# A graph kernel that loads each packed word of two window positions by itself instead of ten at a time

## The chip, the cores and the metric

The kernel runs on one core of a Trainium2 chip. The metric is the device time of one execution in microseconds (us); lower is better. The engines are named as in the profile: PE is TensorE (matmul), PEld its weight load, DVE is VectorE, ACT is ScalarE, POOL is GpSimd, SP is SyncE. An engine's name with a q behind it (DVEq) is its sequencer, the part that reads the instruction stream in order, does register arithmetic, waits on semaphores and hands work to the engine.

## The reference

A stack of four graph networks on one graph of 3125 nodes and 50000 edges, sorted by destination. All of them need sums over edges, which the kernel turns into products with a dense adjacency matrix that it builds first.

```python
edge_index = jnp.stack([src, dst])
h = jnp.maximum(_layernorm(x, axis=-1), 0.0)
x = x + _L0_gnn_ref(h, edge_index, ...)      # agg = segment_sum(x[src], dst), MLP of width 512
h = jnp.maximum(_layernorm(x, axis=-1), 0.0)
x = x + _L1_gnn_ref(h, edge_index, ...)      # three graph convolutions
h = jnp.maximum(_layernorm(x, axis=-1), 0.0)
x = x + _L2_gnn_ref(h, edge_index, ...)      # attention over the edges, twice
h = jnp.maximum(_layernorm(x, axis=-1), 0.0)
x = x + _L3_gnn_ref(h, edge_index, ...)      # two graph convolutions
```

The change lies wholly in the stage that builds the matrix: entry (s, d) is the number of edges from node s to node d.

## The kernel before

The matrix `A` lies in SBUF as 25 tiles of 128 sources (`TILES`), each 3200 columns wide, one column for a destination. The 50000 edges are cut into 400 chunks (`CHUNKS`) of 125. Since the edges are sorted by destination, the destinations of a chunk fall into a window of 20 neighbouring columns (`WIN`). A chunk passes through three engines:

- VectorE makes its one-hot rows. `hot(i, k)` compares an iota with the chunk's keys (line 1104, 125x500) and, once for every four chunks, with the low bits of four chunks' sources (line 1099, 125x512).
- TensorE multiplies the two (line 735), which leaves the chunk's counts, 128 x 500, in one of eight PSUM banks. ScalarE copies the banks of two chunks at a time into `counts` (line 580).
- VectorE adds the counts to a window of all 25 tiles of `A` at once (`add`, line 1133). Its first column is `lo`, the chunk's first destination, which differs from chunk to chunk, so the instruction's address comes out of a register.

The loop on VectorE runs 10 times over 40 chunks (`TURN`), written out in full inside a turn. For each chunk k it issues `hot` for chunk k + 4 (`AHEAD`) and then `add` for chunk k. `add` waits on `s_cnt` (ScalarE has copied the pair; line 1129 and 1131 prepare and hold this wait) and on `s_acc` (the addition before has ended, since windows overlap); the shift or mask that takes `lo` out of its word and the address are register instructions of line 1133. The order of the program is the order on each engine; the engines meet only in semaphores.

Two first destinations are packed into one 32-bit word: `base_pair` holds 200 words on one partition, the lower 12 bits for the even chunk and the rest for the odd one. `first_destinations(k)` reads words out of SBUF into registers of the VectorE sequencer (a TENSOR_LOAD, line 1122). Before, it is called at k = 0 and k = 20 and reads ten words, for twenty chunks. At the end of the stage two more such instructions read the single word `wide`, one on VectorE (line 1145) and one on TensorE (line 739); they choose a path for graphs whose chunks span more than 20 columns, which this graph doesn't need.

When the last addition is done (`s_acc` reaches `BUILT`), ScalarE starts to split the first features into two parts (line 608) and everything else of the program follows.

Of the kernel before, what the change touches and what calls it, by code (L numbers as in the profile page):

```python
# [11 lines left out]
ds = bass.ds  # L12
# [3 lines left out]
N = 3125  # L16
# [13 lines left out]
ROUNDS = -(-N // WIN)  # L30
FAR = 10000.0
TURN = 40
LOADED = 20
PAIR = 4096
BANKS = 8
HT_AT = TILES - 5
# [58 lines left out]
def build(nc, t, ctx):  # L95
# [10 lines left out]
    def take(cols, dt=F32, start=None):  # L106

        a = at[0] if start is None else start
        width = cols if dt in (F32, I32) else -(-cols // 2)
        at[0] = a + width  # L110
        assert at[0] <= ARENA, (at[0], ARENA)
        v = arena[:, a:a + width]
        return v if dt == F32 else v.bitcast(dt)
# [101 lines left out]
    base_pair = take(CHUNKS // 2, I32)[0:1]  # L215
# [501 lines left out]
    def _(pe):  # L717
# [11 lines left out]
        with pe.Fori(0, CHUNKS // TURN) as i:  # L729
# [7 lines left out]

        pe.wait_ge(s_keysb, 7)
        _, flags = nc.values_load_multi_w_load_instructions(
            wide, engines=[mybir.EngineType.PE], min_val=0, max_val=1,  # L740
            skip_runtime_bounds_check_because="a comparison's result")
# [244 lines left out]
    def _(dve):  # L986
# [119 lines left out]
        def hot(i, k):  # L1106

            b = k % HOTS
            if k % GROUP == 0:

                dve.wait_ge(s_out, i * TURN + TURN + k + GROUP - HOTS)
                hot_places(b, i * TURN + k)
            else:
                dve.wait_ge(s_out, i * TURN + TURN + k + 1 - HOTS)
            hot_keys(b, i * TURN + k).then_inc(s_hk, 1)
# [3 lines left out]
        with dve.Fori(0, CHUNKS // TURN) as i:  # L1119
            def first_destinations(k):  # L1120

                words = nc.values_load_multi_w_load_instructions(  # L1122
                    base_pair[:, ds(i * (TURN // 2) + k // 2, LOADED // 2)], engines=[mybir.EngineType.DVE], min_val=0,
                    max_val=N * PAIR, skip_runtime_bounds_check_because="two destinations, each a node: 0 to N - 1")[1]
                return [nc.s_assert_within(lo, 0, N - 1, skip_runtime_bounds_check_because="a node: 0 to N - 1")
                        for word in words for lo in (word & (PAIR - 1), word >> 12)]

            def add(k, lo):
                dve.wait_ge(s_cnt, i * (TURN // 2) + k // 2 + 1 + BANKS // 2)

                dve.wait_ge(s_acc, i * TURN + TURN + k)
                win = A[:, :, ds(lo, WIN)]
                dve.tensor_tensor(win, win, counts[:, k % BANKS, :].rearrange("p (t w) -> p t w", w=WIN),  # L1133
                                  ALU.add).then_inc(s_acc, 1)

            for k in range(TURN):

                if k % LOADED == 0:
                    lows = first_destinations(k)
                hot(i, k + AHEAD)  # L1140
                add(k, lows[k % LOADED])
        dve.wait_ge(s_acc, BUILT - 1)
        dve.wait_ge(s_hk, CHUNKS + AHEAD)

# [1 line left out]
            wide, engines=[mybir.EngineType.DVE], min_val=0, max_val=1,  # L1146
            skip_runtime_bounds_check_because="a comparison's result")
# [376 lines left out]
```

## Time and profile before

| | |
|---|---|
| median of 3 runs | 1662.06 us (1660.86 to 1662.37) |
| the profiled execution, its own time | 1665.3 us |
| its span, first to last instruction | 1663.2 us |
| PE busy over the span | 1404.7 us (84%) |
| DVE busy | 1056.5 us (64%) |
| ACT busy | 673.1 us (40%) |
| the building loop, first addition to the end of the last | 46.2 to 369.0 us |

The profile is taken from one execution, on its own clock; its own time is a little above the median of the other runs, and the span leaves out what lies before the first and behind the last instruction. "Busy" counts what an engine does, not what its sequencer does: a register load shows as idle time of the engine whenever the engine has nothing else queued. Such idle time is put down to "issue" in the view of waits. Successive VectorE instructions may overlap slightly in the records (the second starts before the first has ended).

### The profile page before, as it was taken

Reading aid. Unit: us, or ns where it says so; the run is one execution under the profiler, and the core shown is the slowest. Engines: PE = TensorE matmul, PEld = TensorE weight load, DVE = VectorE, ACT = ScalarE, POOL = GpSimd, SP = SyncE. Lnnn points to the kernel's source line nnn. Section 1 sums busy time; section 2 is a strip of 40 time slices with the busy share of each in tenths; the row PEclk is TensorE's granted clock in tenths of the full one; section 3 lists DMA queues with packets and bytes.
Section 4 is the critical chain, followed back from the end, with each engine's and each line's share of the span. In section 5 each row is a group of like instructions: output and inputs, shape, how many; then the busy total and the mean of one; then the engine's idle time right before and its main releaser. Section 6 shows DMA issues by size and latency. Waiting matters only on the chain.

```text
span 1663.2 us, 26657 instructions
## 1 busy us (share of the span) xinstructions
PE 1404.7 (84%) x6514; PEld 799.2 (48%) x6514; DVE 1056.5 (64%) x3430; ACT 673.1 (40%) x1263; POOL 67.0 (4%) x60
## 2 busy tenths in 40 slices
PE   1676776768999869797969999999899999969797
PEld 1111111116677547575745555555555555547575
DVE  7788888881344433333446888788688887863423
ACT  6666656667777540101023433354254333530100
POOL 4000000000111110000001000000000000010000
PEclk9999999999999989898979999999999999979899
DMA  2000000004333274001031322224022223290010
GB/s 48 1 0 0 0 0 0 0 20 135 119 115 117 81 316 195 0 0 40 1 93 38 86 74 75 75 62 124 0 73 72 78 75 81 114 364 17 0 56 23
DMA packets 106733, 115.10 MB, mean 69 GB/s; under 512 B 10503, under 2 KB 105510, under 8 KB 105766
## 3 DMA queue, kind: packets, MB, share of 16 engines
q1 hardware_dynamic: 106662, 114.31, 21.4%
q8 instruction: 25, 0.41, 0.1%
q14 instruction: 46, 0.38, 0.1%
HBM read 68.45 MB, written 45.84 MB: 69 GB/s over the span
## 4 chain that ended last, share of the span: by engine, by line
PE 73%; DVE 8%; ACT 8%; issue 6%; DVEq 4%; DMA 1%; SPq 0%; POOL 0%; ACTq 0%; POOLq 0%
PE psum L779 25%; PE psum L917 16%; PE psum L927 15%; PE psum L735 7%; ACT arena L580 4%; DVEq L1122 3%; PE psum L820 2%; DVE arena L1104 2%; PE psum L855 2%; PE psum L809 2%; PE psum L797 1%; PE psum L898 1%; ACT arena L640 1%; ACT arena L627 1%; DMA arena<-in_L_gnn_b 1%
## 5 line engine op out<-in xcount | busy, mean ns | idle before, releaser
L779 PE MATMUL psum<-adjacency,arena 128*128 (+1 forms) x3000 | 446.2, 306 | 39.4 <-ACT arena L612 14.4
L779 PEld LDWEIGHTS psum<-adjacency,arena 128*128 128x128 f16 x3000 | 294.4, 100 | 172.8 <-issue 45.9
L735 PE MATMUL psum<-arena 125*128 125x500 f16 x400 | 228.9, 606 | 110.3 <-DVE arena L1104 103.8
L917 PE MATMUL psum<-arena 128*128 (+1 forms) x800 | 320.0, 501 | 1.5 <-ACT arena L686 1.5
L927 PE MATMUL psum<-adjacency,arena 128*128 128x400 f32 x800 | 315.5, 503 | 3.4 <-DVE adjacency L1405 3.4
L580 ACT ACTIVATE arena<-psum 128x1000 f16<-128x1000 f32 x200 | 200.5, 1003 | 122.2 <-PE psum L735 122.2
L1405 DVE CUSTOM_DVE_ANT_0 adjacency<-adjacency 128x400 f32<-128x400 f32 x400 | 225.3, 573 | 16.6 <-ACT adjacency L701 6.8
L701 ACT ACTIVATE adjacency<-adjacency,arena 128x400 f32<-128x400 f32 x400 | 209.4, 614 | 52.7 <-DVE arena L1422 52.7
L1398 DVE CUSTOM_DVE_ANT_0 adjacency<-adjacency,psum 128x400 f32<-128x400 f16 x400 | 225.8, 567 | 7.2 <-PE psum L917 4.5
L927 PEld LDWEIGHTS psum<-adjacency,arena 128*128 128x128 f32 x800 | 152.1, 191 | 123.1 <-DVE adjacency L1405 6.2
L917 PEld LDWEIGHTS psum<-arena 128*128 128x128 f32 x800 | 147.5, 189 | 110.5 <-issue 2.9
L735 PEld LDWEIGHTS psum<-arena 125*128 125x128 f16 x400 | 45.4, 113 | 293.7 <-ACT arena L580 113.9
L1133 DVE TENSOR_TENSOR adjacency<-adjacency,arena 128x500 f16 x400 | 167.8, 419 | 6.9 <-ACT arena L580 6.9
L1104 DVE TENSOR_SCALAR arena<-arena 125x500 f16<-125x500 f16 x404 | 139.4, 346 | 0.0
L608 ACT ACTIVATE arena<-arena 128x640 f16<-128x640 f32 x30 | 23.8, 804 | 231.6 <-DVE arena L1349 229.3
L640 ACT ACTIVATE arena<-psum 128x512 f16<-128x512 f32 (+1 forms) x175 | 95.8, 554 | 50.6 <-PE psum L820 48.2
L703 ACT ACTIVATE adjacency<-psum 128x400 f32 x16 | 8.1, 503 | 261.4 <-PE psum L927 261.4
L1298 DVE TENSOR_SCALAR arena<-psum 128x320 f32<-128x320 f32 x50 | 24.6, 492 | 137.7 <-PE psum L779 136.0
L1308 DVE TENSOR_TENSOR arena<-psum,arena 128x640 f32<-128x640 f32 x25 | 20.6, 825 | 95.0 <-PE psum L855 95.0
L820 PE MATMUL psum<-arena,adjacency 128*128 128x128 f16 x625 | 66.1, 228 | 10.4 <-ACT arena L640 10.0
L1099 DVE TENSOR_TENSOR arena<-arena 125x512 f16<-125x512 f16 x101 | 42.5, 420 | 47.6 <-issue 45.8
L820 PEld LDWEIGHTS psum<-arena,adjacency 128*128 (+1 forms) x625 | 49.7, 101 | 30.9 <-issue 11.4
(155 smaller groups left out, 932.3 us busy)
## 6 DMA issues: line engine op xcount, KB each, us to landing
adjacency<-adjacency_by_dst SPq DMA_DIRECT2D x80, 500.0 KB, 3.7
adjacency_by_src<-adjacency SPq DMA_DIRECT2D x1, 20000.0 KB, 51.1
adjacency_by_dst<-arena SPq DMA_DIRECT2D x150, 128.0 KB, 1.7
adjacency<-adjacency_by_src SPq DMA_DIRECT2D x2, 8000.0 KB, 23.0
x_after_l<-arena SPq DMA_DIRECT2D x10, 320.0 KB, 5.3
arena<-x_after_l SPq DMA_DIRECT2D x10, 320.0 KB, 4.8
arena<-in_x SPq DMA_DIRECT2D x8, 320.0 KB
adjacency<-adjacency_by_src SPq DMA_DIRECT2D x1, 2400.0 KB, 10.4
```

The source lines that it names most:

```text
L580: act.activation(counts[:, b:b + 2, :], psum[:, b:b + 2, 0:KEYS], ACT.Copy).then_inc(s_cnt, 1)
L640: act.activation(stage[n % STAGES][:, 0:k * P], psum[:, 2 + n % 2, 0:k * P], ACT.Copy, accum_out=deg_parts[:, ds(c * BT + q, 1), st // 4:s ...
L701: act.activation(Z[b][:, j, :], Z[b][:, j, :], ACT.Exp, bias=neg_top[:, ds(c, 1)]).then_inc(s_e, 1)
L735: pe.matmul(psum[:, k % BANKS, 0:KEYS], hot_slo[:, k % HOTS // GROUP, :, k % GROUP], hot_key[:, k % HOTS, :], start=True, stop=True).then_ ...
L779: last = pe.matmul(psum[:, bank, 0:HALF], parts[:, k, tt, :], A[:, tt, ds(c * BW + h * HALF, HALF)], start=start, stop=stop)
L820: last = pe.matmul(psum[:, 2 + n % 2, j * P:(j + 1) * P], A[:, st + j, ds((c * BT + q) * P, P)], ident16, start=True, stop=True)
L917: pe.matmul(psum[:, j % SBANKS, 0:SW], HT[:, j * P:(j + 1) * P], HT[:, ds(c * SW, SW)], start=True, stop=True).then_inc(s_s, 1)
L927: pe.matmul(psum[:, 5 + b, 0:SW], H[:, j, :], Z[b][:, j, :], start=(j == 0), stop=(j == TILES - 1))\
L1104: return dve.tensor_scalar(hot_key[:, b, :], iota16[0:EC, :], keyT[:, ds(chunk, 1)], None, ALU.is_equal)
L1133: dve.tensor_tensor(win, win, counts[:, k % BANKS, :].rearrange("p (t w) -> p t w", w=WIN), ALU.add).then_inc(s_acc, 1)
L1398: dve.tensor_tensor_reduce(Z[b][:, j, :], mask[:, j % (2 * SBANKS), :], psum[:, j % SBANKS, 0:SW], 1.0, 0.0, ALU.mult, ALU.max, rowmax[:, ...
L1405: dve.tensor_tensor_reduce(Z[b][:, j, :], Z[b][:, j, :], Ab[b][:, j, :], 1.0, 0.0, ALU.mult, ALU.add, rowsum[:, b, j:j + 1]).then_inc(s_p, 1)
```

## The change

`first_destinations(k)` is called for every even k and reads one word, in place of ten words at k = 0 and k = 20. The word's two halves are unpacked for chunks k and k + 1 as before. Nothing else is edited; `LOADED` goes.

```diff
--- before.py
+++ after.py
@@ -30,7 +30,6 @@
 ROUNDS = -(-N // WIN)
 FAR = 10000.0
 TURN = 40
-LOADED = 20
 PAIR = 4096
 BANKS = 8
 HT_AT = TILES - 5
@@ -1119,11 +1118,11 @@
         with dve.Fori(0, CHUNKS // TURN) as i:
             def first_destinations(k):
 
-                words = nc.values_load_multi_w_load_instructions(
-                    base_pair[:, ds(i * (TURN // 2) + k // 2, LOADED // 2)], engines=[mybir.EngineType.DVE], min_val=0,
-                    max_val=N * PAIR, skip_runtime_bounds_check_because="two destinations, each a node: 0 to N - 1")[1]
+                word = nc.values_load_multi_w_load_instructions(
+                    base_pair[:, ds(i * (TURN // 2) + k // 2, 1)], engines=[mybir.EngineType.DVE], min_val=0,
+                    max_val=N * PAIR, skip_runtime_bounds_check_because="two destinations, each a node: 0 to N - 1")[1][0]
                 return [nc.s_assert_within(lo, 0, N - 1, skip_runtime_bounds_check_because="a node: 0 to N - 1")
-                        for word in words for lo in (word & (PAIR - 1), word >> 12)]
+                        for lo in (word & (PAIR - 1), word >> 12)]
 
             def add(k, lo):
                 dve.wait_ge(s_cnt, i * (TURN // 2) + k // 2 + 1 + BANKS // 2)
@@ -1135,10 +1134,10 @@
 
             for k in range(TURN):
 
-                if k % LOADED == 0:
+                if k % 2 == 0:
                     lows = first_destinations(k)
                 hot(i, k + AHEAD)
-                add(k, lows[k % LOADED])
+                add(k, lows[k % 2])
         dve.wait_ge(s_acc, BUILT - 1)
         dve.wait_ge(s_hk, CHUNKS + AHEAD)
```

Lines behind the removed constant stand one lower: 1122 becomes 1121, 1133 becomes 1132, and so on.

The order of VectorE's instructions, first at chunk 4 of a turn, where `hot` begins with the four chunks' comparison of line 1099. Each piece begins with the addition of chunk 3 and ends with that of chunk 4 (`arena` holds the small tiles, `adjacency` is `A`; ISA and REGISTER_ALU rows are register work of the sequencer; what stands in brackets are semaphores). Before:

```order
L1133 TENSOR_TENSOR adjacency<-adjacency,arena 128x25x20
L1111 REGISTER_ALU
L1099 ISA [waits chunk_product_ready]
L1099 TENSOR_TENSOR arena<-arena 125x512
L1104 ISA
L1104 TENSOR_SCALAR arena<-arena 125x500
L1129 REGISTER_ALU
L1133 REGISTER_ALU [waits chunk_added,chunk_pair_counts_ready]
L1133 ISA
L1133 TENSOR_TENSOR adjacency<-adjacency,arena 128x25x20
```

And with the change:

```order
L1132 TENSOR_TENSOR adjacency<-adjacency,arena 128x25x20
L1121 ISA
L1121 TENSOR_LOAD arena
L1110 REGISTER_ALU
L1098 ISA [waits chunk_product_ready]
L1098 TENSOR_TENSOR arena<-arena 125x512
L1103 ISA
L1103 TENSOR_SCALAR arena<-arena 125x500
L1128 REGISTER_ALU
L1132 REGISTER_ALU [waits chunk_added,chunk_pair_counts_ready]
L1132 ISA
L1132 TENSOR_TENSOR adjacency<-adjacency,arena 128x25x20
```

An address row and a register load now stand between the addition of chunk 3 and everything that belongs to `hot` for chunk 8. Chunks 0 and 20 have these two rows before and after; there only the number of words differs, ten before and one now.

The second place is chunk 6 of a turn, where `hot` has only the line of the keys; the pieces run from the addition of chunk 5 to that of chunk 6. Before:

```order
L1133 TENSOR_TENSOR adjacency<-adjacency,arena 128x25x20
L1104 ISA [waits chunk_product_ready]
L1104 TENSOR_SCALAR arena<-arena 125x500
L1129 REGISTER_ALU
L1131 REGISTER_ALU [waits chunk_pair_counts_ready]
L1133 REGISTER_ALU [waits chunk_added]
L1133 ISA
L1133 TENSOR_TENSOR adjacency<-adjacency,arena 128x25x20
```

And with the change:

```order
L1132 TENSOR_TENSOR adjacency<-adjacency,arena 128x25x20
L1121 ISA
L1121 TENSOR_LOAD arena
L1103 ISA [waits chunk_product_ready]
L1103 TENSOR_SCALAR arena<-arena 125x500
L1128 REGISTER_ALU
L1130 REGISTER_ALU [waits chunk_pair_counts_ready]
L1132 REGISTER_ALU [waits chunk_added]
L1132 ISA
L1132 TENSOR_TENSOR adjacency<-adjacency,arena 128x25x20
```

Again the two rows stand ahead of the comparison. Over a turn the loads grow from 2 to 20, on VectorE alone; the rows of the other engines are the same but for the line numbers.

## Rows read from the trace of the kernel before

**Rows 1.** The page's first line: span and instructions of the profiled execution.

```profile
span 1663.2 us, 26657 instructions
```

**Rows 2.** The stretch of the loop: length; busy PE, PEld, DVE, ACT, POOL; clock; DMA share; GB/s.

```profile
46.10:369.00 322.90, 226.41 (x395) 44.75 (x395) 277.02 (x898) 199.36 (x199) 0.00 (x0) 1.00 0.00 0
```

**Rows 3.** Who VectorE waited for from 46 to 369 us: total us, times, longest.

```profile
DVE arena L1099 <- issue: 45.8, 19, 2.7
DVE adjacency L1133 <- ACT arena L580: 6.9, 1, 6.9
```

**Rows 4.** Register loads by line: count, ns min/median/max, first and last start.

```profile
L1122 DVEq TENSOR_LOAD <-arena x20: 2281/2284/2545, 35.8 to 352.6; - x20
...
L1145 DVEq TENSOR_LOAD <-arena x1: 316/316/316, 369.0 to 369.0; - x1
...
L739 PEldq TENSOR_LOAD <-arena x1: 482/482/482, 366.2 to 366.2; - x1
```

**Rows 5.** Line 1122 alone from 75 to 79 us, same columns as above.

```profile
L1122 DVEq TENSOR_LOAD <-arena x1: 2283/2283/2283, 75.8 to 75.8; - x1
```

**Rows 6.** VectorE in order of time, 59 to 79 us: start, duration, instruction, [idle before].

```profile
59.03 0.42 DVE L1133 TENSOR_TENSOR adjacency<-adjacency,arena 128x500 f16 x1
61.68 0.42 DVE L1099 TENSOR_TENSOR arena<-arena 125x512 f16<-125x512 f16 x1 [2.23 <-issue]
...
62.28 0.42 DVE L1133 TENSOR_TENSOR adjacency<-adjacency,arena 128x500 f16 x1
...
62.87 0.42 DVE L1133 TENSOR_TENSOR adjacency<-adjacency,arena 128x500 f16 x1
...
63.51 0.42 DVE L1133 TENSOR_TENSOR adjacency<-adjacency,arena 128x500 f16 x1
...
64.10 0.42 DVE L1133 TENSOR_TENSOR adjacency<-adjacency,arena 128x500 f16 x1
...
65.03 0.41 DVE L1133 TENSOR_TENSOR adjacency<-adjacency,arena 128x500 f16 x1
...
78.33 0.43 DVE L1099 TENSOR_TENSOR arena<-arena 125x512 f16<-125x512 f16 x1 [2.68 <-issue]
```

**Rows 7.** The chain of waits from 58 to 63 us: start, duration, holder.

```profile
58.30 0.03 issue
58.33 0.05 DVEq L1133
...
58.62 0.04 DVEq L1131
...
59.15 2.31 DVEq L1122
61.45 0.03 issue
...
61.57 0.06 DVEq L1099
...
61.76 0.07 issue
61.83 0.04 DVEq L1129
61.87 0.05 issue
...
61.99 0.04 DVEq L1133
```

**Rows 8.** All engines in order of time at the loop's first and last addition.

```profile
46.17 0.42 DVE L1133 TENSOR_TENSOR adjacency<-adjacency,arena 128x500 f16 x1 [6.90 <-ACT arena L580]
...
368.59 0.42 DVE L1133 TENSOR_TENSOR adjacency<-adjacency,arena 128x500 f16 x1
...
369.66 1.36 ACT L608 ACTIVATE arena<-arena 128x640 f16<-128x640 f32 x2 [2.03 <-DVEq L1177]
```


## Prediction

> **What bounds the kernel now.** I read the stretches first. The loop that builds the matrix runs from 46.17 us, the first addition, to 369.01 us, the end of the last [rows 8]. In that stretch of 322.9 us VectorE shows 277.0 us of busy time, TensorE 226.4, ScalarE 199.4, and the DMA share is 0.00 [rows 2]; so VectorE is the fullest engine, and no transfer takes part. The view of waits then tells what the rest of VectorE's time is: 45.8 us in 19 waits put down to "issue", each ahead of line 1099, and one wait of 6.9 us for ScalarE at the very start [rows 3]. It waits for TensorE or ScalarE at no other place. So TensorE and ScalarE deliver in time, and VectorE with its sequencer sets the pace of this stage. Behind the last addition ScalarE starts at 369.66, having idled for a VectorE semaphore [rows 8]; all of the rest follows from there. A microsecond more in the loop is a microsecond more in the span of 1663.2 us [rows 1].
>
> What are the 19 idle stretches? The lines' own rows answer: line 1122 is a register load, 20 of them, 2284 ns in the median for ten words [rows 4]. The chain of waits shows one from inside: the load holds the chain from 59.15 for 2.31 us, and only then come the register rows of the next comparison [rows 7]. The sequencer works in order, and nothing that stands behind the load is handed to the engine before the load has ended, not even the comparison of line 1099, which doesn't need the word. In time order: addition at 59.03, next instruction at 61.68, 2.23 us idle [rows 6].
>
> **What one load costs, by the number of its words.** The trace has a load of a single word on this same sequencer, line 1145: 316 ns [rows 4]. Ten words cost 2284, so each further word costs (2284 - 316) / 9 = 219 ns and what comes once per load is 97 ns. 200 words in 20 loads: 45.7 us. The same 200 words in 200 loads of 316 ns: 63.2 us. The sequencer gets 17.5 us more of load time; what matters is how much of either lies beside other work.
>
> The single-word load of line 1145 started with VectorE idle, while the new ones start beside a running addition. Does that lengthen them? At the turn of the loop, 75.8 us, the load takes 2283 ns [rows 5] and VectorE idles 2.68 us, longer than the load [rows 6]: it began with the engine empty. At 59.15 it began beside an addition, with 2.23 us of idle time for a load of 2.31 [rows 6, 7]. Half of the 20 loads are of either sort, and the median over all lies 3 ns above the smallest [rows 4]. Running engine or not, the load takes the same, and it does not wait for the engine to finish. I take 0.316 us. Bounds from the nearest rows: below, 228 ns, a tenth of the ten-word load, if nothing comes once per load; above, 482 ns, the single-word load on TensorE's sequencer, and 577 ns, if the 261 ns by which the first load of line 1122 (2545) exceeds the median [rows 4] came with every load.
>
> **Part 1, the 20 places that keep a load** (k = 0 and 20). The engine is idle throughout these, so the shortening counts in full: 2.284 - 0.316 = 1.97 us. The first one counts for nothing, as the first addition waits 6.9 us for ScalarE anyway [rows 8]. Saved: 19 x 1.97 = 37.4 us.
>
> **Part 2, 80 new loads ahead of line 1099** (k = 4, 8, 12 ... of a turn, without 20). Without a load the step from addition to addition is 65.03 - 64.10 = 0.93 us [rows 6]. With a load, I take the place at 59 us apart: load start 0.12 us behind the addition's start (59.03 to 59.15), load of 2.31 us to 61.46, next addition at 62.28, which is 0.82 us behind the load's end [rows 6, 7]. With one word: 0.12 + 0.32 + 0.82 = 1.26 us, which is 0.33 more. The addition of 0.42 us hides little of the load, since the comparison could have started 0.33 us behind it but now can't before the load has ended. 80 x 0.33 = 26.4 us.
>
> **Part 3, 100 new loads ahead of line 1104** (k = 2, 6, 10 ...). Without a load the step is 63.51 - 62.87 = 0.64 us [rows 6]. With a load the engine's own work is short (comparison and addition), so I look at the sequencer. Behind the load stand, one after the other, the comparison's register row, the rows of the two waits (1129, 1131) and those of the addition (1133). Rows of the chain give gap 0.03, row 0.06, gap 0.07, 1129 0.04, gap 0.05, 1131 0.04, gap 0.05, 1133 0.04, gap 0.03, 1133 0.05, gap 0.05 [rows 7], in sum 0.51 us. Step: 0.12 + 0.32 + 0.51 = 0.95 us, which is 0.31 more. In the step without a load most of these rows ran beside the addition before; the load pushes them behind itself, so nearly its whole length counts. 100 x 0.31 = 31.0 us.
>
> The odd chunks have no load; their step of 0.59 to 0.60 us (62.87 - 62.28, 64.10 - 63.51) [rows 6] stays.
>
> **Sum:** 31.0 + 26.4 - 37.4 = +20.0 us, a slower kernel. In symbols, with D the length of a single-word load, it is about 199 x D - 43 us (180 new loads and 19 that shrink; 19 x 2.28 = 43): the price decides, and the break-even is at D = 0.216 us. TensorE and ScalarE get more room (about 0.3 us per pair of chunks), so they don't become the bound. Span 1663.2 + 20.0 = 1683.2; own time 1665.3 + 20.0 = 1685.3, and since that execution stands 3.2 us above the median, I add the difference to the median: **1682.1 us**.
>
> The Trainium skill (Runtime: NRT & Kernel Launch, section "Instruction fetch mechanics") states that a register load costs about 200 ns per register even in bulk. The trace agrees with that slope (219 ns a word), but it also shows 97 ns that come once per load; by the page alone 200 registers would cost the same in both kernels, and by D = 0.2 the sum would be an estimated -3 us. The Trainium skill (DMA: Bandwidth & Descriptors, section "Latency and other measured facts") names a floor of about 600 ns for such a load. No load in this trace shows that floor, since line 1145 took 316 ns; by the page D would be 0.6 and the sum an estimated +76 us.
>
> **The rivals.**
> - *A price by the word.* If the single-word load of line 1145 was dear by chance and a load costs by its words alone, D is 0.228 and the sum 199 x 0.228 - 43 = +2.4 us: 1664.5. For it speaks that ten words make most of the 2284; against it a direct row of 316 ns. The rule of about 200 ns a register points here.
> - *A dearer short load.* In the loop a load may pay more than at its end: with 482 ns +53 us (1715), with 577 ns +72 us (1734). For it: the one on TensorE's sequencer, and the first load of line 1122. Against it: 19 loads of 2281 to 2305 ns without any scatter, beside work or not. The floor of 600 ns points here.
> - *Faster: the load hides behind the addition.* At each new place the addition runs 0.42 us, the load begins 0.12 us into it. If the short load held up its sequencer for less than 0.216 us in total, the 37 us saved at k = 0 and 20 would outweigh the rest; if the comparison were still handed over in time, at D below about 0.1 us, the new places would cost nothing and the saving would stand alone: 19 x (2.28 - 0.1) = 41 us less, 1621. Against it: a load's end, not the use of its word, releases the next row (0.03 us behind it) [rows 7], and no row shows a load under 316 ns.
> - *No real change.* If every load were covered by a wait of TensorE or ScalarE that shows nowhere, the time would stay at 1662. Against it: VectorE shows no such wait [rows 3].
>
> **How the numbers follow.** Forecast, +20 us with the step sizes good to some 10 us: 0.80. By the word: 0.06, on the edge between same and slower. Dearer: 0.08. Hidden: 0.03. No change: 0.03. A measurement of this kernel tells 0.2%, some 3.3 us, from nothing. Faster 0.03; same 0.06; slower 0.91. The range: the forecast's own, with D from 0.26 to 0.40 us (+9 to +37) and the steps as they are, is 1671 to 1699; the dearer load beyond it and the two cases without change make up what is left out.
>
> **What would show it.** 200 loads of line 1121 at 0.30 to 0.33 us each, save perhaps the first. Additions at steps of about 1.26, 0.60, 0.95, 0.60 us through every four chunks. The loop ends near 389 us. Idle time of VectorE under "issue" stays about where it is, near 44 us, now cut into some 100 pieces of 0.24 us (0.7 at the turn) ahead of line 1098 and 100 of 0.16 us ahead of line 1103; so the added 20 us show less as idle time than as overlap lost between neighbouring instructions. I am wrong if D in the loop is not 0.316, if waits on ScalarE (line 580) appear ahead of the additions, or if anything behind the loop moves other than by the shift.

## The result, and the profile after

The changed kernel takes 1681.41 us (median of 3 runs, 1680.93 to 1681.67) against 1662.06 before: 1.0118 times the time, 95% interval 1.0095 to 1.0141. It is slower by 19.4 us, where 20.0 us were forecast. The profiled execution has a span of 1679.4 us.

The loop first, at its two ends (start, duration, instruction, idle before):

```profile
46.17 0.42 DVE L1132 TENSOR_TENSOR adjacency<-adjacency,arena 128x500 f16 x1 [8.71 <-ACT arena L579]
...
389.66 0.42 DVE L1132 TENSOR_TENSOR adjacency<-adjacency,arena 128x500 f16 x1
...
391.11 1.36 ACT L607 ACTIVATE arena<-arena 128x640 f16<-128x640 f32 x2 [3.05 <-DVEq L1176]
```

The first addition starts at 46.17 us as before; the last one ends at 390.08 instead of 369.01 [rows 8]. The loop is 343.9 us long against 322.8, which is +21.1 us. In the stretch of the loop (length; busy PE, PEld, DVE, ACT, POOL; clock; DMA share; GB/s) these rows answer to [rows 2]:

```profile
46.10:390.10 344.00, 230.86 (x395) 44.72 (x395) 298.29 (x898) 199.43 (x199) 0.00 (x0) 1.00 0.00 0
```

ScalarE's 199.4 us are the same as before, TensorE's 230.9 for the same 395 matmuls are 4.5 more, and VectorE shows 298.3 us busy instead of 277.0 [rows 2], with not one instruction more. The instructions are no longer either: their lengths add up to 347.3 us before and 348.1 now. So what grew is time in which only one of them runs: where two neighbours lay on each other by 0.04 to 0.09 us, they now lie end to end or apart behind a load. The loads themselves (count, ns min/median/max):

```profile
L1121 DVEq TENSOR_LOAD <-arena x200: 299/305/559, 35.8 to 388.2; - x100
```

200 loads of 305 ns in the median, 11 ns under the one of line 1145 [rows 4]; the 559 is again the first, 254 ns above the median, as the 2545 was 261 above its own. VectorE's waits within the loop:

```profile
DVE arena L1098 <- issue: 20.3, 90, 0.2
DVE arena L1103 <- issue: 16.5, 97, 0.3
DVE adjacency L1132 <- ACT arena L579: 8.7, 1, 8.7
DVE arena L1098 <- PE psum L734: 5.9, 9, 0.7
```

The 45.8 us of 19 long waits [rows 3] have become 42.7 us in 196 short ones (20.3 + 16.5 + 5.9). Whoever reads only the idle time sees a gain of 3 us in a loop that is 21 us longer. The spacing of the additions tells the truth; four steps in order of time:

```profile
62.24 0.42 DVE L1132 TENSOR_TENSOR adjacency<-adjacency,arena 128x500 f16 x1
62.88 0.43 DVE L1098 TENSOR_TENSOR arena<-arena 125x512 f16<-125x512 f16 x1 [0.22 <-issue]
...
63.49 0.42 DVE L1132 TENSOR_TENSOR adjacency<-adjacency,arena 128x500 f16 x1
...
64.08 0.42 DVE L1132 TENSOR_TENSOR adjacency<-adjacency,arena 128x500 f16 x1
64.66 0.35 DVE L1103 TENSOR_SCALAR arena<-arena 125x500 f16<-125x500 f16 x1 [0.16 <-issue]
65.04 0.42 DVE L1132 TENSOR_TENSOR adjacency<-adjacency,arena 128x500 f16 x1
...
65.63 0.42 DVE L1132 TENSOR_TENSOR adjacency<-adjacency,arena 128x500 f16 x1
```

From addition to addition (the steps of this text): 1.25 us with line 1098 in between (62.24 to 63.49), 0.59, 0.96 with line 1103 alone behind a load (64.08 to 65.04), 0.59. Before these were 0.93, 0.59, 0.64 and 0.59 [rows 6].

### The profile page after: what moved, and what is told of

It is laid out like the page before. It is cut to its first block, busy times and chain, and to the rows that moved or that the text cites. A ratio compares the mean times of both kernels' runs of the same rounds, so it can differ in the third digit from the quotient of the medians.

```text
span 1679.4 us, 27017 instructions
## 1 busy us (share of the span) xinstructions
PE 1408.8 (84%) x6514; PEld 799.2 (48%) x6514; DVE 1077.7 (64%) x3430; ACT 673.2 (40%) x1263; POOL 67.0 (4%) x60
## 3 DMA queue, kind: packets, MB, share of 16 engines
q1 hardware_dynamic: 106662, 114.31, 21.1%
## 4 chain that ended last, share of the span: by engine, by line
PE 67%; DVE 11%; issue 9%; DVEq 6%; ACT 4%; DMA 1%; SPq 0%; POOL 0%; ACTq 0%; POOLq 0%
PE psum L778 24%; PE psum L926 16%; PE psum L916 16%; DVE arena L1103 3%; DVEq L1121 3%; PE psum L819 2%; DVE adjacency L1132 2%; PE psum L854 2%; PE psum L808 2%; PE psum L796 2%; ACT arena L639 1%; PE psum L897 1%; PE psum L734 1%; DVEq L1132 1%; ACT arena L626 1%
## 5 line engine op out<-in xcount | busy, mean ns | idle before, releaser
L734 PE MATMUL psum<-arena 125*128 125x500 f16 x400 | 233.1, 606 | 126.4 <-DVE arena L1103 113.5
L700 ACT ACTIVATE adjacency<-adjacency,arena 128x400 f32<-128x400 f32 x400 | 209.4, 614 | 46.2 <-DVE arena L1421 46.2
L1103 DVE TENSOR_SCALAR arena<-arena 125x500 f16<-125x500 f16 x404 | 139.8, 347 | 17.0 <-issue 16.5
L1098 DVE TENSOR_TENSOR arena<-arena 125x512 f16<-125x512 f16 x101 | 43.0, 425 | 26.3 <-issue 20.3
```

The lines of the kernel that those rows point to most:

```text
L700: act.activation(Z[b][:, j, :], Z[b][:, j, :], ACT.Exp, bias=neg_top[:, ds(c, 1)]).then_inc(s_e, 1)
L734: pe.matmul(psum[:, k % BANKS, 0:KEYS], hot_slo[:, k % HOTS // GROUP, :, k % GROUP], hot_key[:, k % HOTS, :], start=True, stop=True).then_ ...
L1103: return dve.tensor_scalar(hot_key[:, b, :], iota16[0:EC, :], keyT[:, ds(chunk, 1)], None, ALU.is_equal)
```

## The experiments

The theory is that of the prediction: the sequencer works in order, a load holds it for its whole length, and that length is one piece per load plus one per word. The rivals are that the place behind the addition hides most of a load, that the words alone count, or that the comparison's lateness is the loss rather than the sequencer's time.

Since nothing behind the loop was edited, the loop's length, from the first addition's start (46.2 us in every profile) to the last one's end, is set beside the times. The ratios are against runs of the kernel before that were taken beside them on the same chip; there it took 1661.20 us (25 runs, 1654.05 to 1667.30) beside e1 to e4, 1664.67 (23 runs, 1658.94 to 1669.20) beside e5 to e8, and 1662.60 (17 runs, 1657.45 to 1667.06) beside e9.

| kernel | loads x words | loop, us | time, us | ratio (95% interval) |
|---|---|---|---|---|
| before | 20 x 10 | 322.8 | 1662.06 | |
| changed | 200 x 1 | 343.9 | 1681.41 | 1.0118 (1.0095 to 1.0141) |
| e1, every word twice | 400 x 1 | 444.1 | 1778.69 | 1.0711 (1.0671 to 1.0752) |
| e2, two words | 100 x 2 | 333.9 | 1668.45 | 1.0041 (1.0024 to 1.0057) |
| e3, four words | 50 x 4 | 328.3 | 1660.49 | 1.0000 (0.9981 to 1.0019) |
| e4, twenty words | 10 x 20 | 319.7 | 1661.42 | 0.9998 (0.9980 to 1.0016) |
| e5, comparisons first | 200 x 1 | 335.6 | 1671.98 | 1.0038 (1.0020 to 1.0056) |
| e6, loaded earlier | 200 x 1 | 329.2 | 1665.70 | 1.0016 (1.0003 to 1.0030) |
| e7, every word twice, turns of 16 | 400 x 1 | 421.6 | 1754.43 | 1.0552 (1.0524 to 1.0579) |
| e8, the kernel before again | 20 x 10 | 322.9 | 1658.43 (1 run) | |
| e9, twenty words, comparisons first | 10 x 20 | 318.6 | 1660.18 | 0.9982 (0.9966 to 0.9997) |

### e8: how far does a profile of the same kernel repeat?

Expected:

> The kernel before once more, for a second profile of it: how far do the loop (322.84 us from first to last addition) and what follows it (1294.2 us in the kernel before, 1284.0 to 1292.4 in the others, where nothing was edited) repeat? My theory: the loop repeats within 0.5 us, and what follows scatters by some 5 us whatever the loop does, so that the loop's length is the sharper measure. Rival (the change also shortens what follows the loop by 5 us): what follows is 1294 us again, within 1 us.

The stretches of the loop and of what follows, in this second profile (columns as above):

```profile
46.10:369.10 323.00, 226.35 (x395) 44.67 (x395) 277.04 (x898) 199.58 (x199) 0.00 (x0) 1.00 0.00 0
369.10:1656.30 1287.20, 1164.90 (x6093) 746.77 (x6093) 748.30 (x2443) 441.17 (x1023) 47.16 (x46) 0.96 0.27 88
```

And what follows the loop in the first profile of the same kernel:

```profile
369.10:1663.20 1294.10, 1171.38 (x6093) 749.93 (x6093) 748.24 (x2443) 441.55 (x1023) 47.09 (x46) 0.95 0.27 87
```

The loop repeats within 0.1 us (322.87 against 322.84). What follows took 1287.2 us here and 1294.1 there, with the same instructions; TensorE is busy 6.5 us longer in the slower one at a granted clock of 0.95 against 0.96. So the 5 us by which the changed kernel's remainder is shorter (1679.4 - 390.1 = 1289.3) lie within what the same kernel does by itself, and the +19.4 us of the medians fit the loop's +21.1 within that scatter. The rival of a shortened remainder is out. What moves the clock of the remainder from run to run wasn't tried.

### e2, e3, e4: the price of a load by its words

```diff
-LOADED = 20
+LOADED = 4
```

That is e2, an edit of the kernel before; e3 has 8 and e4 has 40 in this place.

Expected of e2, e3 and e4:

> The kernel before with two words per load, every four chunks: 100 loads, all ahead of line 1099. My theory (a load is 84 ns and 220 ns a word, from 305 and 2284 ns): a load of 0.524 us; 80 new ones at 0.53 us each (0.12 behind the addition, 0.82 ahead of the next, against a step of 0.93) are +42.8, 19 loads shortened by 1.76 are -33.4, together +9 us over the kernel before, about 1671 us. Rival by-the-word (what counts is words, and the loss of the changed kernel came from where the loads of chunk 2 of four stand): the 200 words cost the same, about 1662 to 1665 us. Rival (the number of interruptions counts, whatever they hold): half of the change's loss or more, above 1675 us.

> The kernel before with four words per load, at chunks 0, 8, 16, 24 and 32 of a turn: 50 loads. My theory: a load of 84 + 4 x 220 = 964 ns. 40 new ones at 0.97 us are +38.8; the ten at chunk 20 go with their whole step excess, 3.23 - 0.93 = 2.30 us each, -23.0; nine at chunk 0 shorten by 1.32, -11.9; together +4 us over the kernel before, about 1666 us. Rival (number of interruptions, of whatever length): 50 loads against 20 and 200 would give about +3 us as well and would not be told apart here, but its load would then not have the length of 0.96 us in the rows.

> The kernel before with twenty words in one load at the start of a turn: 10 loads. My theory: a load of 84 + 20 x 220 = 4.48 us; the ten loads at chunk 20 go, -23.0 us, and nine at chunk 0 grow by 2.20 us, +19.8: -3 us against the kernel before, about 1659 us. Rival (what a load costs once is nothing, words alone count): no change, 1662 us. Rival (a long stall lets TensorE and ScalarE run dry and costs extra): over 1665 us, with waits of VectorE for ScalarE behind the load.

The loads of the three (count, ns min/median/max), e2:

```profile
L1122 DVEq TENSOR_LOAD <-arena x100: 520/524/778, 35.8 to 376.4; - x100
```

e3:

```profile
L1122 DVEq TENSOR_LOAD <-arena x50: 959/965/1224, 35.8 to 367.6; - x50
```

e4:

```profile
L1122 DVEq TENSOR_LOAD <-arena x10: 4484/4489/4740, 35.8 to 333.5; - x10
```

With the changed kernel's 305 ns for one word and 2284 for ten [rows 4] there are five lengths on one line: (4489 - 305) / 19 = 220 ns a word and 85 ns a load give 525, 965, 2285 and 4485 where 524, 965, 2284 and 4489 were measured. The loop follows: +11.0 us (forecast +9), +5.4 (+4) and -3.1 (-3). In e4 the step at the turn is 5.85 us against 3.65 before, longer by what the load itself grew (2.2 us), so the longer stall costs nothing beside its own length. In e2 the steps show that nothing of a load is hidden:

```profile
62.88 0.41 DVE L1133 TENSOR_TENSOR adjacency<-adjacency,arena 128x500 f16 x1
...
63.48 0.42 DVE L1133 TENSOR_TENSOR adjacency<-adjacency,arena 128x500 f16 x1
...
64.11 0.42 DVE L1133 TENSOR_TENSOR adjacency<-adjacency,arena 128x500 f16 x1
...
64.71 0.42 DVE L1133 TENSOR_TENSOR adjacency<-adjacency,arena 128x500 f16 x1
65.57 0.42 DVE L1099 TENSOR_TENSOR arena<-arena 125x512 f16<-125x512 f16 x1 [0.45 <-PE psum L735]
...
66.17 0.41 DVE L1133 TENSOR_TENSOR adjacency<-adjacency,arena 128x500 f16 x1
```

The steps without a load are 0.60 and 0.63 us as before. The load's own can be read in the row of line 1099: it starts 0.86 us behind the addition at 64.71, and that is 0.12 + 0.52 + 0.22, the three pieces of [rows 6, 7] with the shorter load. So the words alone don't decide, since e2 is slower than before with the same 200 words. Nor do the interruptions alone: by their number the loop of e2, with 80 more of them against 180 more in the changed kernel, would have grown by 80/180 of 21.1, or 9.4 us, and that of e3, with 30 more, by 3.5; the loads' lengths forecast 9 and 4, so these two don't tell the rivals apart. The lengths in the rows do, on one line from one word to twenty, and so do the loops of e4 and e1: by their number, ten fewer loads would take 1.2 us off and 200 more than in the changed kernel would add 23, where 3.1 less and 100 more were measured. In their times e3 and e4 can't be told from the kernel before; their loops can.

A trap lies in e2's view of waits, which puts its idle time down to TensorE:

```profile
DVE arena L1099 <- PE psum L735: 48.0, 99, 0.9
```

99 waits for TensorE appear where there were none, though TensorE does the same work. The view names the last semaphore event ahead of the instruction, and the register load leaves no such event. Its own row and the spacing of the additions (0.94 us plus the load's length where line 1099 follows, be it one, two, four or ten words: 1.25, 1.47, 1.91 and 3.23 us in the median) say what it is.

### e1 and e7: double the suspected cost

e1, an edit of the changed kernel (the word is read twice, each copy serves one chunk):

```diff
                 if k % 2 == 0:
-                    lows = first_destinations(k)
+                    lows = [first_destinations(k)[0], first_destinations(k)[1]]
```

Expected:

> The changed kernel, but each word is loaded twice in a row (the first copy serves the even chunk, the second the odd one): 400 loads, no other row added. My theory (the sequencer works in order, a load holds it for its whole length, and none of a load at these places is hidden): each of the 199 loads that count pays 0.305 us, the changed kernel's median, and a gap of 0.035 us, so 199 x 0.34 = +68 us over the changed kernel, about 1749 us, with even steps of about 1.59 (chunk 0 of four) and 1.29 us (chunk 2 of four). Rival (the addition hides most of a load, and the change's loss came from something else, such as broken pipelining with TensorE and ScalarE): the second load costs much less or more than its length; with the 0.3 us that an addition has left after the load's start, under +20 us, below 1702 us.

400 loads appear, at an unchanged price:

```profile
L1121 DVEq TENSOR_LOAD <-arena x400: 300/309/562, 35.8 to 488.1; - x134
```

The even steps are 1.59 us and 1.30 us in the median, as expected: a second load adds its length and a gap, 0.34 us, at either place, and the addition hides none of it. But the loop is 444.1 us, not the 412 that 199 x 0.34 us would make, and the time 1778.69 us, not 1749: this was a miss. The chain of waits at the end of a turn (start, duration, holder) shows where the rest is:

```profile
86.30 0.06 DVE adjacency L1132
...
86.39 0.07 DVEq L1118
86.46 2.97 issue
89.43 0.09 DVEq L1118
...
89.56 0.31 DVEq L1121
89.86 0.03 issue
89.90 0.31 DVEq L1121
```

The branch at 86.39 us takes 0.07, then nothing issues for 2.97 us until the first row of the next turn; at the other turns of e1 it is 2.7 to 3.0 us, in the changed kernel 0.24 to 0.28. In the kernel before, the whole step at the turn was 0.42 us longer than the one at chunk 20 (medians 3.65 and 3.23). The instruction queue (packets, MB, share of 16 engines) answers, from 46.1 to 467 us:

```profile
q14 instruction: 47, 0.39, 0.3%
```

47 packets of code were fetched while the loop ran: five in a turn, three of them around the branch at its end and one each near chunks 8 and 23. Before and in the changed kernel there are 3 in the loop, all in its first turn, and 1 near its end on another queue. The loop's code on VectorE had grown: one turn leaves 278 rows in the trace before (the sequencer's included), 314 in the changed kernel's and 334 here. The nine steps at the turn take 4.49 to 4.77 us where 2.01 were to be expected, which is 24 of the 32 us. The rest is at chunks 8, 23 and 38 of each turn, longer by 0.36, 0.18 and 0.35 us; two of these lie where packets are fetched, and what holds chunk 38 wasn't followed. e7 takes the same doubled loads in turns of 16 chunks, so the loop's code is shorter:

```diff
-TURN = 40
+TURN = 16
```

Expected:

> The kernel with every word loaded twice, with turns of 16 chunks instead of 40 (25 turns of the loop, on VectorE, ScalarE and TensorE alike), so that the loop's code on VectorE is about 0.4 of its length. My theory for the 3 us by which each turn was too long with doubled loads: the loop's code no longer stayed where the sequencer reads it and had to be fetched again at each turn (49 packets of the instruction queue within that loop). With short turns no fetch, and the step at the turn's start about 2.0 us (1.67 and 0.34); loop 344 + 68 + 15 more turns at 0.42 = 418 us, against 444.1. Rival (doubled loads bring TensorE and ScalarE out of step, which costs 3 us a turn): 25 turns instead of 10 at the long step, 444 us or more.

The queue in the same stretch, and additions around one turn of the loop:

```profile
q14 instruction: 2, 0.02, 0.0%
```

```profile
209.42 0.42 DVE L1132 TENSOR_TENSOR adjacency<-adjacency,arena 128x500 f16 x1
...
211.01 0.41 DVE L1132 TENSOR_TENSOR adjacency<-adjacency,arena 128x500 f16 x1
...
211.60 0.42 DVE L1132 TENSOR_TENSOR adjacency<-adjacency,arena 128x500 f16 x1
...
212.89 0.42 DVE L1132 TENSOR_TENSOR adjacency<-adjacency,arena 128x500 f16 x1
...
213.49 0.42 DVE L1132 TENSOR_TENSOR adjacency<-adjacency,arena 128x500 f16 x1
...
215.49 0.41 DVE L1132 TENSOR_TENSOR adjacency<-adjacency,arena 128x500 f16 x1
```

Two packets instead of 47, and the step at the turn (213.49 to 215.49) is 2.00 us as forecast, beside 1.59 (209.42 to 211.01) and 1.29 (211.60 to 212.89) elsewhere. The loop is 421.6 us with 25 turns, near the 418 expected; the rival of engines out of step, at 444 or more, is out. The Trainium skill (Runtime: NRT & Kernel Launch, section "Instruction fetch mechanics") states that a taken branch whose target isn't in the current two pages of instruction memory must wait for a fetch. The traces agree, at 2.7 to 3.0 us a turn in e1. Where between 314 and 334 rows the limit lies in this program no run here shows, nor whether it is the length of the loop's code alone or also where the code begins.

### e5 and e6: is it the place?

e5, an edit of the changed kernel:

```diff
+                hot(i, k + AHEAD)
                 if k % 2 == 0:
                     lows = first_destinations(k)
-                hot(i, k + AHEAD)
                 add(k, lows[k % 2])
```

Expected:

> The changed kernel, with the comparisons of a chunk (lines 1098 and 1103) ahead of the word's load instead of behind it; same 200 loads. My theory (it is the sequencer that the load holds, and the addition's own register rows still stand behind it): at chunk 0 of four the comparisons, 0.6 us of engine work, now run beside the load, and the step falls from 1.25 to about 1.10 us; at chunk 2 of four the sequencer's rows alone set the step, in either order, and it stays at 0.95. Loop from first to last addition about 329 us against 343.9 of the changed kernel and 322.8 before; time about 1666 us. Rival (the loss is that the comparison comes late, and VectorE lacks work): with the comparison queued first the load is hidden, steps of about 0.94 and 0.64 us, loop near 285 us, time near 1625. Rival (the place doesn't matter): 344 us, 1681.

Steps of e5 in order of time:

```profile
201.69 0.42 DVE L1132 TENSOR_TENSOR adjacency<-adjacency,arena 128x500 f16 x1
202.03 0.35 DVE L1103 TENSOR_SCALAR arena<-arena 125x500 f16<-125x500 f16 x1
202.65 0.42 DVE L1132 TENSOR_TENSOR adjacency<-adjacency,arena 128x500 f16 x1 [0.28 <-issue]
...
203.25 0.42 DVE L1132 TENSOR_TENSOR adjacency<-adjacency,arena 128x500 f16 x1
203.59 0.42 DVE L1098 TENSOR_TENSOR arena<-arena 125x512 f16<-125x512 f16 x1
203.92 0.35 DVE L1103 TENSOR_SCALAR arena<-arena 125x500 f16<-125x500 f16 x1
204.39 0.42 DVE L1132 TENSOR_TENSOR adjacency<-adjacency,arena 128x500 f16 x1
```

With the comparison handed over before the load, the step of chunk 2 is 202.65 - 201.69 = 0.96 us, the same as with the load ahead of it (0.96), though VectorE now has its comparison at 202.03 and then waits. The step with line 1098 is 204.39 - 203.25 = 1.14 instead of 1.25. So at chunk 2 the late comparison is no part of the loss: there the load delays the addition's own register rows. At chunk 0 of four, where VectorE has 0.6 us of comparisons, their lateness is 0.11 us of the 0.32. The loop of 335.6 us lies between my 329 and the 344 of the rival that the place doesn't matter, far from the 285 of a hidden load. It is longer than I forecast because the step is 1.14 and not 1.10 us and because two of the nine such places in each turn (chunks 8 and 24) take 1.24 to 1.27 us, in the first turn 1.50 and 1.48. In the first turn the packets of code are fetched near just these two (two at 53.5 us and one at 67.3), and the changed kernel takes 1.50 and 1.49 us there as well; what holds them in the later turns, in which no packet is fetched, wasn't found.

e6 issues each load where the sequencer waits for the addition before:

```diff
                 hot(i, k + AHEAD)
+                if k == 0:
+                    lows = first_destinations(0)
+                if k % 4 == 0:
+                    later = first_destinations(k + 2)
+                if k % 4 == 3 and k + 1 < TURN:
+                    later = first_destinations(k + 1)
                 add(k, lows[k % 2])
+                if k % 2:
+                    lows = later
```

Expected:

> Single-word loads, each issued earlier, where the sequencer has time: behind the comparisons at chunk 0 of four the word for chunk 2, behind those at chunk 3 the word for the next chunk 0; 200 loads again. My theory: at chunk 0 the step is about 1.10 us (1.25 in the changed kernel), at chunk 2 it falls to 0.64 (0.95), at chunk 3 it grows from 0.60 to about 0.79, since there the sequencer waits 0.2 us for the addition before. Loop about 318 us, some 5 us under the kernel before; time about 1657. Rival (single-word loads are a loss wherever they stand): loop at 329 us or more, time above 1666.

Additions of e6 in order of time:

```profile
200.33 0.42 DVE L1132 TENSOR_TENSOR adjacency<-adjacency,arena 128x500 f16 x1 [0.17 <-issue]
...
201.46 0.42 DVE L1132 TENSOR_TENSOR adjacency<-adjacency,arena 128x500 f16 x1
...
202.06 0.42 DVE L1132 TENSOR_TENSOR adjacency<-adjacency,arena 128x500 f16 x1
...
202.70 0.42 DVE L1132 TENSOR_TENSOR adjacency<-adjacency,arena 128x500 f16 x1
...
203.54 0.42 DVE L1132 TENSOR_TENSOR adjacency<-adjacency,arena 128x500 f16 x1 [0.16 <-issue]
```

The step of chunk 2 is back at 0.64 us (202.06 to 202.70), but that of chunk 0 of four is 1.13 (200.33 to 201.46), not 1.10, and chunk 3 takes 0.84 us (202.70 to 203.54), not 0.79; the turn's start, with two loads, takes 1.99. The loop is 329.2 us, not 318. This was a miss of mine. About 5 of the 11 us are the 90 steps of chunk 3: the sequencer's own wait of 0.2 us for the addition before hides less of a 0.30 us load than I had counted, the step grew by 0.25 and not by 0.19. About 6 more are the 90 steps of chunk 0, 1.17 us in the mean with chunks 8 and 24 at 1.25 to 1.27 as in e5. The rival's line was drawn at 329 us and at 1666; the loop lies on it and the time just under it. So single-word loads remain at a loss at every place tried, here of 6 us in the loop and 0.16% (0.03% to 0.30%) in time.

### e9: fewest loads, cheapest place

e4 with the order of e5. Expected:

> Twenty words in one load at the start of a turn, issued behind the comparisons of chunk 0: the cheapest of the tried places with the fewest loads. My theory (a load holds the sequencer 84 ns and 220 ns a word, and only the engine work that is already queued hides it): the loop with twenty words ahead of the comparisons took 319.7 us against 322.84 before; putting single-word loads behind the comparisons took 0.12 us off the step at the turn's start, so ten turns give about -1.2 us: loop 318.5 us, 4 us under the kernel before, about 0.25%, at the edge of what the timing can tell. Rival (a long load hides the whole 0.6 us of the comparisons): loop 314 us. Rival (no gain from the place): 319.7 us.

The loop is 318.6 us, as forecast to 0.1 us. In time it is 0.9982 of the kernel before (0.9966 to 0.9997), the only one of the kernels here that is faster than it beyond its interval, by some 3 us of a forecast 4, and its interval ends close to 1.

## Why the prediction was right

- **The bound.** VectorE with its sequencer set the pace before and after; the one real wait for ScalarE, at the start, grew from 6.9 to 8.7 us, by 1.8 of the 2.0 us by which the first load is shorter, and the prediction was right to count nothing for that load. The 5.9 us put down to TensorE are the nine loads at the turn, named as in e2.
- **The length of a load.** Predicted 0.316 us from the single row of line 1145, found 0.305. The argument that a running addition doesn't lengthen it held. The rivals of a price by the word (0.228) and of a dearer short load (0.482 or 0.577) fell. The figure of about 200 ns a register (the Trainium skill, Runtime: NRT & Kernel Launch, section "Instruction fetch mechanics") lies near the measured slope of 220 ns, but the 85 ns a load come on top. The floor of about 600 ns (the Trainium skill, DMA: Bandwidth & Descriptors, section "Latency and other measured facts") does not hold for these loads: 305 ns were measured, and the measurement decides.
- **Part 1**, the 20 places that keep a load: 1.98 us saved at each of 19 (3.23 to 1.25 at chunk 20, 3.65 to 1.67 at the turn), 37.6 us against 37.4.
- **Part 2**, ahead of line 1099: mean step 1.256 against 0.931 us, 80 x 0.325 = 26.0 us against 26.4.
- **Part 3**, ahead of line 1104: mean step 0.965 against 0.637 us, 100 x 0.328 = 32.8 us against 31.0. That the sequencer's rows and not the engine set this step is what e5 shows: the engine's part could be moved ahead of the load without a change.
- **The sum.** 32.8 + 26.0 - 37.6 = +21.2 us in the loop against a measured 21.1 and a forecast 20.0. The term that was off most is part 3, by 1.8 us: the load was 0.011 us shorter than taken, but the rows around it were longer (0.965 - 0.305 = 0.66 us instead of the 0.63 summed up from the chain). Chunk 2 of each turn makes 0.8 us of this, with 1.04 us instead of the 0.96 of the other nine places; why wasn't followed.
- **What was luck.** With the measured 0.305 us in the prediction's own formula, 199 x 0.305 - 43, the loop would have grown by 17.7 us; the load that was taken too long and the rows that were taken too short offset each other. And that the time came within 0.6 us of the forecast is luck beyond that, since what follows the loop scatters by several us by itself.
- **What would show it.** Steps of 1.26, 0.60, 0.95, 0.60 were forecast, 1.25, 0.59, 0.96, 0.59 came; idle near 44 us, 42.7 came; loop's end near 389, 390.1 came. The opposite rival, a load hidden by the addition, is excluded by e1 and e2, where the whole of a further load is in the step.

What stays open is the scatter of several us behind the loop, which the change doesn't touch.

## What to carry to other kernels

Look at the instructions that the busy time doesn't count. Here a register load on an engine's sequencer held everything behind it in the program, and the price of one load came out of two rows, as length against number of words. (Every engine instruction behind a load has register rows of its own ahead of it in this kernel; whether one without them would pass the load no run shows.) Then ask which rows stand behind it and whether the step is set by the engine or by its sequencer, since handing the engine its work first helps only in the first case. Judge by the spacing of a repeated instruction, not by the sum of idle time or the name that a view of waits gives it; and count the rows when unrolled code grows, since a loop's body that no longer stays loaded costs time on top of what was added (32 us beside 68 in e1).

## What the runs showed of the hardware

A register load on VectorE's sequencer takes 85 ns and 220 ns a word, from one word to twenty, beside a running instruction or not (2283 ns with the engine empty, 2284 in the median, for ten words); the first one in the program takes some 250 ns more in every kernel. A loop of 334 rows a turn on VectorE (e1) fetched code anew in each turn and issued nothing for 2.7 to 3.0 us at its branch, where one of 314 (the changed kernel) fetched in its first turn alone and stood 0.24 to 0.28 us.
